# Channel statistics of y: running sums over strips on GpSimd in place of transposes on TensorE and batch statistics on VectorE

## The edit

TensorE's transposes of y, VectorE's `bn_stats` on them and the aggregation of y are gone. GpSimd keeps two running sums per image in `y_acc`, elementwise over the strips: of y less a pivot row, and of the square of that. Once an image TensorE sums both over rows and columns with 14 matmuls against a column of 1/(H*W), and VectorE forms mean and variance in `y_moments`. The pivot is the mean of x plus a constant, brought into row form by one more matmul and a copy an image.

```diff
+                def sum_strip(t, u, n, first):
+                    strip = y_strip[u][:, :, :]
+                    row = pivot_row[:, :].unsqueeze(1).broadcast_to([H, WS, C])
+                    if first:
+                        pool.wait_ge(pivot_evac, n + 1)
...
+                        nc.gpsimd.tensor_copy(pivot_row[:, :], pivot_next[:, :]).then_inc(pivot_kept, 1)
...
+                            pool.wait_ge(y_sums_mm, n)
+                        pool.wait_ge(y_done, 2 * (t + 1))
+                        nc.gpsimd.tensor_tensor(y_acc[:, 0], strip, row, ALU.subtract).then_inc(y_summed, 2)
+                        pool.wait_ge(y_summed, 4 * t + 2)
+                        nc.gpsimd.tensor_tensor(y_acc[:, 1], y_acc[:, 0], y_acc[:, 0], ALU.mult).then_inc(y_summed, 2)
+                    else:
+                        pool.wait_ge(y_summed, 4 * t)
+                        pool.wait_ge(y_done, 2 * (t + 1))
+                        nc.gpsimd.tensor_tensor(y_dev[:, 0], strip, row, ALU.subtract).then_inc(y_summed, 1)
+                        pool.wait_ge(y_summed, 4 * t + 1)
+                        nc.gpsimd.tensor_tensor(y_dev[:, 1], y_dev[:, 0], y_dev[:, 0], ALU.mult).then_inc(y_summed, 1)
+                        nc.gpsimd.tensor_tensor(y_acc[:, 0], y_acc[:, 0], y_dev[:, 0], ALU.add).then_inc(y_summed, 1)
+                        pool.wait_ge(y_summed, 4 * t + 2)
+                        nc.gpsimd.tensor_tensor(y_acc[:, 1], y_acc[:, 1], y_dev[:, 1], ALU.add).then_inc(y_summed, 1)
+
                 def step(n, j, u, prev, ahead):          # GpSimd
                     t = n * NW + j
                     for i in range(NCH):
                         subtract(t, i)
+                    if prev:
+                        if isinstance(j, int) and j == 0:
+                            sum_strip(t - 1, 1 - u, n - 1, False)
+                        else:
+                            sum_strip(t - 1, 1 - u, n, isinstance(j, int) and j == 1)
...
-                def y_statistics(t, slot):               # VectorE, once a step
-                    for b, wn in enumerate((4, WS - 4)):
-                        dve.wait_ge(yT_done, 2 * t + b + 1)
-                        nc.vector.bn_stats(y_bn[:, bass.ds(slot, 1), b, :].rearrange("c a s -> c (a s)"),
-                                           bk(3 + b)[0:C, 0:H * wn]).then_inc(y_stats, 1)
...
-                    nc.vector.bn_aggr(mv[:, 1, :], y_agg_in[:, :, :, :].rearrange("c a b s -> c (a b s)")).then_inc(agg_dve, 1)
+                def y_moments(n):                        # VectorE, once an image
+                    dve.wait_ge(y_sums_mm, n + 1)
+                    nc.vector.tensor_copy(y_sums_sb[:, :], ps_scores[0:C, 0, 496:500]).then_inc(y_moments_done, 1)
+                    dve.wait_ge(y_moments_done, 5 * n + 1)
+                    nc.vector.tensor_tensor(mv[:, 1, 0:1], y_sums_sb[:, 0:1], pivot_col[:, :], ALU.add).then_inc(y_moments_done, 1)
+                    nc.vector.tensor_tensor(y_sums_sb[:, 1:2], y_sums_sb[:, 0:1], y_sums_sb[:, 0:1], ALU.mult).then_inc(y_moments_done, 1)
+                    dve.wait_ge(y_moments_done, 5 * n + 3)
+                    nc.vector.tensor_tensor(mv[:, 1, 1:2], y_sums_sb[:, 2:3], y_sums_sb[:, 1:2], ALU.subtract).then_inc(y_moments_done, 1)
+                    nc.vector.tensor_copy(pivot_col[:, :], pivot_bc[:, 0:1]).then_inc(y_moments_done, 1)
...
+                    if isinstance(j, int) and j == 1 and not (isinstance(n, int) and n == 0):
+                        y_moments(n - 1)
                     normalise_out(t, 0, 7)
...
-                    if prev:
-                        y_statistics(t - 1, j)
...
+                        dve.wait_ge(y_summed, 4 * (t - 2) + 1)       # in residual, beside y_stored
...
+                def y_sums(n):                           # TensorE, once an image
+                    pe.wait_ge(y_summed, 4 * NW * (n + 1))
+                    for s in range(2):
+                        for w in range(WS):
+                            mm = nc.tensor.matmul(ps_scores[0:C, 0, 496 + 2 * s:498 + 2 * s], y_acc[:, s, w, :], mean_col[:, :],
+                                                  start=w == 0, stop=w == WS - 1)
+                    mm.then_inc(y_sums_mm, 1)
+
+                def pivot_form(i):
+                    pe.wait_ge(agg_copy, 5 * i + 5)
+                    nc.tensor.matmul(ps_scores[0:H, 0, ROWS:ROWS + C], pivot_bc[:, 0:H], ident[0:C, 0:C], start=True, stop=True).then_inc(pivot_mm, 1)
...
-                    if prev and not (isinstance(t, int) and t == 1):
-                        pe.wait_ge(y_stats, 2 * (t - 1))
                     values()
...
                     weighted_values(0, 7)
                     if end_near:
                         group_means(n + 1)
+                    if isinstance(j, int) and j == 1 and not (isinstance(n, int) and n == 0):
+                        y_sums(n - 1)
                     pe.wait_ge(exp_done, NCH * (t + 1))
                     transpose_p(1)
...
-                    if more:
-                        pe.wait_ge(k_evac_act, 2 * len(ACT_KEYS) * (t + 2))
-                        pe.wait_ge(k_evac_dve, 2 * len(DVE_KEYS) * (t + 2))
-                    if prev:
-                        transposes(y_strip[1 - u], yT_done)
+                    if isinstance(j, int) and j == 1 and not (isinstance(n, int) and n == 0):
+                        pe.wait_ge(y_moments_done, 5 * n - 4)
                     pe.wait_ge(on_done, 2 * t + 1)
                     transpose_o(0, 7)
```

More of the change, by code:

```diff
@@ L116, in attention_then_conv @@
             sem("pt_done"), sem("pt_evac"), sem("av_done"), sem("recip_done"), sem("on_done"))
-        ot_done, ot_evac, proj_done, y_done, yT_done, y_stats = (
-            sem("ot_done"), sem("ot_evac"), sem("proj_done"), sem("y_done"), sem("yT_done"), sem("y_stats"))
+        ot_done, ot_evac, proj_done, y_done = sem("ot_done"), sem("ot_evac"), sem("proj_done"), sem("y_done")
+        y_summed, y_sums_mm, y_moments_done = sem("y_summed"), sem("y_sums_mm"), sem("y_moments_done")
+        pivot_mm, pivot_evac, pivot_kept, pivot_const = sem("pivot_mm"), sem("pivot_evac"), sem("pivot_kept"), sem("pivot_const")
         agg_dve, agg_pe, agg_pool, norm_ready, bc_ready = (
@@ L166, in attention_then_conv @@
             x_bn = sbb("x_bn", [C, NW, 2, 6])
-            y_bn = sbb("y_bn", [C, NW, 2, 6])
-            y_agg_in = sbb("y_agg_in", [C, NW, 2, 6])
+            y_acc = sbb("y_acc", [H, 2, WS, C])
+            y_dev = sbb("y_dev", [H, 2, WS, C])
+            mean_col = sbb("mean_col", [H, 2])
+            y_sums_sb = sbb("y_sums_sb", [C, 4])
+            pivot_add = sbb("pivot_add", [C, 1])
+            pivot_bc = sbb("pivot_bc", [C, 128])
+            pivot_col = sbb("pivot_col", [C, 1])
+            pivot_next = sbb("pivot_next", [H, C])
+            pivot_row = sbb("pivot_row", [H, C])
             mv = sbb("mv", [C, 2, 2])
@@ L389, in _ @@
                 nc.gpsimd.memset(p_sb[:, :, :, :], 0.0).then_inc(setup_pool, 1)
-                nc.gpsimd.memset(y_bn[:, :, :, :], 1.0).then_inc(setup_pool, 1)
-                nc.gpsimd.memset(y_agg_in[:, :, :, :], 1.0).then_inc(setup_pool, 1)
+                nc.gpsimd.memset(mv[:, 1, :], 1.0).then_inc(setup_pool, 1)
+                nc.gpsimd.memset(mean_col[:, :], 1.0 / (H * W)).then_inc(setup_pool, 1)
                 nc.gpsimd.memset(minus_half[:, :], -0.5).then_inc(setup_pool, 1)
@@ L429, in _ @@
                 power(0)
+                def sum_strip(t, u, n, first):
[3 more added lines that the diff above has]
+                        pool.wait_ge(pivot_evac, n + 1)
+                        if not (isinstance(n, int) and n == 0):
+                            pool.wait_ge(y_summed, 4 * t)
+                        pool.sem_inc(pivot_const, 1)
+                        nc.gpsimd.tensor_copy(pivot_row[:, :], pivot_next[:, :]).then_inc(pivot_kept, 1)
+                        pool.wait_ge(pivot_kept, n + 1)
+                        if not (isinstance(n, int) and n == 0):
+                            pool.wait_ge(y_sums_mm, n)
[4 more added lines that the diff above has]
+                    else:
+                        pool.wait_ge(y_summed, 4 * t)
+                        pool.wait_ge(y_done, 2 * (t + 1))
[5 more added lines that the diff above has]
+                        nc.gpsimd.tensor_tensor(y_acc[:, 1], y_acc[:, 1], y_dev[:, 1], ALU.add).then_inc(y_summed, 1)
                 def step(n, j, u, prev, ahead):
@@ L445, in _ @@
                 walk(pool, step)
+                sum_strip(NI * NW - 1, 1, NI - 1, False)
                 power(NI + 1)
@@ L499, in evac_v @@
                     nc.scalar.activation(*v_halves(0), ACT.Copy).then_inc(v_evac_act, 1)
[L502 to L507, removed]
                 def step(n, j, u, prev, ahead):
@@ L528, in step @@
                         rows_out(n)
+                        if more:
+                            pivot_out(n + 1)
```

(66 more changed lines are left out.)

## What the kernel has to compute

```python
# group normalisation: 32 groups of 3 channels, mean and variance over H, W and the group
def _gn(v, G=32, eps=1e-5): ...

# layer 0: attention in shifted 7x7 windows, 3 heads of 32 channels
x = x + attention(_gn(x), qkv_w, qkv_b, proj_w, proj_b, bias_table)      # this is y
# layer 1: 5x5 depthwise convolution as a gate
g = _gn(x)
x = x + ((conv5x5(g, kernel) * alpha + bias) * g + g)
```

## The kernel as it stood

| what | value |
|---|---|
| time, median of 3 runs | 9094.64 us (9085.6 to 9102.5) |
| the profiled execution's own time | 9090.02 us |
| its span | 9088.2 us |
| granted TensorE clock, mean | 0.947 |

### Its profile

The page is one execution under the profiler, slowest core; times in us unless marked ns, Lnnn a source line. Parts: engine busy times, 40 slices in busy tenths (PEclk is TensorE's granted clock), DMA queues, the critical chain, the costliest instruction groups (busy, mean ns, idle before and its releaser), DMA issues. The chain is left out here.

```text
span 9088.2 us, 324141 instructions
## 1 busy us (share of the span) xinstructions
PE 8003.4 (88%) x118096; PEld 6686.6 (74%) x118096; DVE 6782.4 (75%) x12770; ACT 5807.5 (64%) x10803; POOL 2286.5 (25%) x2136
## 2 busy tenths in 40 slices
PE   7999999999999999999999999999999477777776
PEld 6777777777777777777777777777777366666665
DVE  7888888888888888888888888888887344444443
ACT  5666665656666666666666666666665577777776
POOL 2211111111111111111111111111121254444444
PEclk9999999999999999999999999999999788888888
DMA  3222222222222222222222222222221688888887
GB/s 126 76 73 72 72 73 69 72 70 72 70 73 72 72 73 73 71 73 73 71 72 72 71 73 73 71 71 73 72 77 50 168 177 180 178 177 184 183 180 154
DMA packets 1097220, 875.26 MB, mean 96 GB/s; under 512 B 958885, under 2 KB 981976, under 8 KB 1091844
## 3 DMA queue, kind: packets, MB, share of 16 engines
q1 hardware_dynamic: 1092868, 850.63, 38.7%
q0 software_dynamic: 3584, 13.69, 0.4%
HBM read 509.56 MB, written 355.49 MB: 95 GB/s over the span
## 5 line engine op out<-in xcount | busy, mean ns | idle before, releaser
L421 POOL TENSOR_TENSOR t_sb<-t_sb,mx 113x441 f32<-113x441 f32 (+1 forms) x1536 | 1276.6, 845 | 5323.4 <-DVE mx L651 5323.4
L1075 PE MATMUL bank<-z,band 128*64 128x112 f32 x24576 | 1423.0, 273 | 573.1 <-ACT z L1052 439.9
L488 ACT ACTIVATE p_sb<-t_sb 113x441 f32<-113x441 f32 (+1 forms) x1536 | 818.5, 533 | 1619.6 <-POOL t_sb L421 1562.0
L1075 PEld LDWEIGHTS bank<-z,band 128*64 128x64 f32 x24576 | 1284.8, 145 | 711.4 <-ACT z L1052 563.8
L1052 ACT ACTIVATE z<-y_img,rows 128x116 f32<-128x116 f32 x3072 | 1484.0, 581 | 450.0 <-DMA y_img<-y_patch 381.3
L781 PE MATMUL ps_scores<-k_sb,q_sb 96*49 96x147 f32 x16384 | 1300.3, 302 | 125.7 <-issue 110.0
L1105 DVE SCALAR_TENSOR_TENSOR gated_z<-bank,small,z 128x464 f32<-128x464 f32 x768 | 538.4, 701 | 1144.0 <-PE bank L1075 1136.9
L1084 POOL TENSOR_TENSOR y_img<-gated_z,y_img 128x464 f32<-128x464 f32 x512 | 955.1, 1891 | 1024.0 <-DVE gated_z L1105 1023.9
L781 PEld LDWEIGHTS ps_scores<-k_sb,q_sb 96*49 96x49 f32 x16384 | 1021.1, 129 | 229.0 <-issue 223.6
L811 PEld LDWEIGHTS bank<-v_sb,pt 113*49 113x49 f32 x24576 | 895.7, 128 | 205.3 <-issue 111.5
L644 DVE TENSOR_TENSOR t_sb<-ps_scores,bias_sb 113x441 f32<-113x441 f32 (+1 forms) x1536 | 854.7, 556 | 191.3 <-PE ps_scores L781 184.7
(11 more groups left out here) (78 smaller groups left out, 11080.1 us busy)
## 6 DMA issues: line engine op xcount, KB each, us to landing
y_img<-y_patch SPq DMA_DIRECT2D x128, 1392.0 KB, 22.9
out<-y_img SPq DMA_DIRECT2D x512, 294.0 KB
xres<-in_x SPq DMA_DIRECT2D x485, 252.0 KB
xin<-in_x SPq DMA_DIRECT2D x470, 252.0 KB
y_patch<-y_strip SPq DMA_DIRECT2D x1152, 70.9 KB
y_patch<-y_strip SPq DMA_DIRECT2D x384, 73.5 KB
y_patch<-y_strip SPq DMA_DIRECT2D x288, 60.8 KB
xres<-in_x SPq DMA_DIRECT2D x485, 34.1 KB
```

Of the source, the lines that this page charges most:

```text
L421: nc.gpsimd.tensor_tensor(t_sb[0:PAIRP, p0:p1], t_sb[0:PAIRP, p0:p1], mx[0:PAIRP, p0:p1].unsqueeze(3).broadcast_to([PAIRP, p1 - p0, NH, TOK]),
L488: nc.scalar.activation(p_sb[0:PAIRP, :, p0:p1, 0:TOK].rearrange("q h p k -> q p h k"), t_sb[0:PAIRP, p0:p1], ACT.Exp).then_inc(exp_done, 1)
L1075: mm = nc.tensor.matmul(conv_bank(g)[rows_, BLK * i + b0:BLK * i + b0 + OUTB], band[:, block, CG * g + i, rows_], z[g % 3][:, i, NWB * blo ...
```

## Forecast, written ahead of the run

The attention part bounds the kernel: 512 strip steps, each a chain between TensorE, VectorE and ScalarE. 96 and 64 us less, 70 and 10 us more: 80 us less, 9015 us, 8 times in 10 within 8940 to 9110.

## Measured

The edit cost 1.8% of the run time.

| | us |
|---|---|
| before, median of 4 runs | 9090.12 (9085.31 to 9102.5) |
| after, median of 4 runs | 9254.53 (9244.42 to 9284.95) |
| ratio | 1.0184, 95% interval 1.0157 to 1.0212 |
| span of the profiled execution after | 9246.0, granted clock 0.935 |

The account below looks back on a forecast made before the run.

Parts of the forecast that it names:

- this term: Once an image, ahead of the output's normalisation: column-sum matmuls and moments add 2.25 us less overlap, times 31, 70 us more.
- 14 column-sum matmuls: Once an image on TensorE: 14 small matmuls at 0.55/4 us each, 1.9 us added.
- Five tiny VectorE operations: Once an image, ahead of the normalisation of the output: some five tiny operations, together 0.9 us added.
- no stretching of VectorE beside GpSimd's subtractions: VectorE operations that run beside GpSimd's subtractions were expected not to get longer; no time was put down.
- The end of an image: Second aggregation (1.01 us) and VectorE's 0.55 us wait for y's transposes go: 2.0 us an image, 64 us less.
- The steps within an image: Of 0.87 us of removed TensorE work about 0.2 us lies on the chain; 480 steps, 96 us less.
- The first strips of an image: The pivot's matmul and copy: 10 us more in all.
- GpSimd: Four operations of 672 elements a strip, 1.4 us each, 5.7 us together, fit before the next subtraction with 2.4 us spare.
- The rival of 2.7 us an operation: GpSimd's four operations take 11 us, subtractions come 3 us late, kernel ends near 9800 us; slower at all: 0.20.

## Review

### Why the prediction was wrong

The prediction was 80 us less, 9015 us; measured were 164 us more, 9254.5 us, outside its range of 8940 to 9110.

**Main cause.** The sums over GpSimd's accumulators and the moments made from them stand, once an image, on the chain between VectorE and TensorE, and cost 6.1 us there. Left out alone, they gave 207 us back by the medians (9047.3 us) and 181 us by the profiled runs, and the interval between two residual additions that holds them returned from 18.78 us to 12.70 us. The prediction placed this term rightly and put it at 2.25 us an image, 70 us in all; it is 6.1 us, some 188 us. Three parts were mis-sized:

- *14 column-sum matmuls at a quarter of the 0.55 us of four transposes, 1.9 us.* They show as 28 instructions in 2.54 us: a float32 matmul appears as two passes, a transpose as one (`x28` for 14 matmuls, `x4` for four transposes). The price came from a row of another kind of instruction. Behind the keys 1.85 us of it were exposed.
- *Five tiny VectorE operations, 0.9 us.* They take 2.04 us, since the product, 96 partitions by one element, takes 1.59 us instead of 0.15. It has two operands in SBUF, and GpSimd's subtraction of 1.60 us, which waited for the same column sums, began 0.02 us before it. With GpSimd made to wait for the moments the product took 0.15 us in all 32 cases. The Trainium skill, "SBUF — State Buffer", section "SBUF: two separate sides", calls the port pair that VectorE and GpSimd share an exclusive lock: a VectorE instruction with two SBUF inputs waits for the whole of a GpSimd instruction that reads SBUF and started first. The trace agrees: starts 0.02 us apart with GpSimd first, ends 0.01 us apart. The prediction saw no stretching of VectorE beside GpSimd's subtractions. In the kernel before, what runs beside them has an operand in PSUM or only one operand, and the change adds an operation of the other kind.
- *Nothing was put down for TensorE's clock.* At the end of the passes of two columns, or in the wait of 2.35 us behind them, the granted clock falls to the lower of its two levels for some 7 us (clock of the interval 0.82, before 1.00), which makes the way from there to the next residual addition 2.26 us longer. Fourteen filler transposes in the wait cut the half clock from 7.4 to 4.7 us an image. In the two images in which the clock then did not fall the interval took 16.73 us, against 18.78 us in the mean without the fillers.

The rest of the account was too hopeful as well. Apart from this term the prediction had 150 us less. With the column sums and moments left out the kernel took 9047.3 us, 43 us less than before the change.

**The end of an image.** Predicted: 2.0 us off an image for the aggregation and the wait for y's transposes. Measured: the interval of strip 15 is 1.81 us shorter. The size came out by luck in part. In five of 28 images TensorE was at half clock there for 6.8 us as before, and the interval fell from 18.6 to 17.6 us only, about the 1.01 us of the aggregation. In the other 23 the half clock lasted 3.4 us and the interval was 16.6 us. The prediction has no such term, and what shortened the half clock is not shown.

**The steps within an image.** Predicted: 0.2 us off each of 480. Measured: 12.84 to 12.64 us in every second step, but only 12.96 to 12.94 in the others, 1.3 us an image or 40 us instead of 96. The others begin at the return of the loop, where TensorE has an issue gap ahead of its scores. Timelines of the kernel before, of the one after, and of the one with fillers in the wait:

```profile
3069.57 0.68 PEld L781 LDWEIGHTS ps_scores<-k_sb,q_sb 96*49 96x49 f32 x12 [0.30 <-issue]
```

```profile
3060.01 0.68 PEld L835 LDWEIGHTS ps_scores<-k_sb,q_sb 96*49 96x49 f32 x12 [0.51 <-issue]
...
3072.64 0.67 PEld L835 LDWEIGHTS ps_scores<-k_sb,q_sb 96*49 96x49 f32 x12 [0.16 <-issue]
```

```profile
3056.25 0.68 PEld L835 LDWEIGHTS ps_scores<-k_sb,q_sb 96*49 96x49 f32 x12 [0.72 <-issue]
```

The gap grew from 0.30 to 0.51 us and took the 0.2 us back; in the kernel with fillers, whose loop body has the same instructions, it is 0.72 us. What sets its length stays open.

**The first strips of an image.** Predicted: 10 us for the pivot. Measured: with the pivot's matmul and copies left out the kernel took 9170.5 us, 84 us less, although they add only about 0.3 us to an image. Of the 93 us by which the profiled run was shorter 21 us lie in the convolution, which that edit does not touch. The rest goes with TensorE's half clock, which in the kernel after lasts much longer in 12 of 31 images (strip 1 takes 15.1 to 15.5 us there instead of 12.64): 11.3 us in the intervals of strips 0 and 1 in the mean, 7.7 us without the pivot, 6.9 us before the change. Putting transposes back at that place made the kernel slower, 9287.9 us, and with GpSimd's sums left out 16 images had the long stretch. The loss in these strips goes with the half clock. With the pivot left out the long stretches were rare (3 images), but other edits moved their number too, from none to 19, so that the pivot's work brings them is not shown; why some images have them stays open.

**GpSimd.** Predicted: four operations of 1.4 us, 5.7 us in all, that fit with 2.4 us to spare. Measured: 1.31 to 1.61 us, 6.1 us in all, 1.7 us to spare. The rival of 2.7 us an operation, as GpSimd's strided addition would have it, did not come true; the kernel is slower for another reason. With GpSimd's sums left out it took 9210.0 us, 45 us less. The interval with the clash became 1.4 us shorter, 43 us over the kernel, and the steps within an image kept their length. Ordering GpSimd behind the moments, which cures the clash too, brought 15 us only, as the half clock in strips 0 and 1 grew. The Trainium skill, "GPSIMD Engine Reference", section "Elementwise — side-by-side cycle accounting", has 4497 ns for the addition of 2048 float32 elements, 2.2 ns each; 1.61 us for 672 here, 2.4 ns each with the fixed part, agrees.

### What to carry to other kernels

- Work moved to an idle engine must come back: price the joining piece by its place in the chain, per instruction of its own kind (a float32 matmul as two passes), and look what TensorE's clock does at it. Here 3 ms of hidden work on GpSimd cost some 45 us, and the 4.6 us of column sums and moments an image that bring its result back cost 180 to 207 us.
- Before GpSimd gets long instructions, look for VectorE instructions with two SBUF operands at the same moment, however small: one of 0.15 us waited 1.4 us. Ordering GpSimd behind them cures the clash.
- Where the granted clock is below 1 in some intervals, tabulate intervals by position in the loop. A local gain can be taken back by the clock elsewhere (1.5 us an image gained with GpSimd ordered behind the moments, 15 us of 45 left). And a forecast that comes out in the sum can be wrong in its terms (1.81 us measured for 2.0 at the end of an image, of which 1.0 us was the work removed).

### What the runs showed of the hardware

- TensorE fell to half clock at the end of 28 passes of two columns or up to 1.7 us behind it in all 31 images of the kernel after. With fillers in the wait, which left it no idle gap above 0.6 us in those images, it still fell in 29 of 31. In one of them the next six transposes took 1.39 us instead of 0.85 us.
- Ahead of the first strip of an image TensorE idles 3.9 us in both kernels. The half clock in the intervals of strips 0 and 1 was 6.9 us before and 11.3 us after, and it moved with edits elsewhere: 12 images with a long strip 1 in the kernel after, 19 with GpSimd behind the moments, 16 without GpSimd's sums, 3 without the pivot, none with transposes put back in strips 15 and 0 (there the interval up to strip 0 took 22.35 us, with 12.9 us of half clock). The Trainium skill, "TensorE: Matmul & The Clock Gate", section "Loop structure matters more than you think", says that the loop nest decides whether matmuls stay at the full clock; here whole images differ with the same loop nest.
- The issue gap at a loop's return was 0.30 us before the change, 0.51 us with instructions removed from the loop's body, and 0.72 us with an edit outside the body alone. The last step is worth some 30 us over the kernel.
